# Four stores in a row, then four loads, in place of one store and one load in turn

## The diff under test

`LAG = 2` becomes `GROUP = 4`. SP now issues the stores of four chunks, each once its sums are there, and then four loads, each once the store four chunks back has landed. For sample n the loads of chunk numbers k = 0 to 11 bring chunks k + 4 of sample n + 1, and those of k = 12 to 15 bring chunks k - 12 of sample n + 2.

```diff
-    LAG = 2
+    GROUP = 4
...
-                for k in range(CHUNKS):
-                    sp.wait_ge(chunk_added[k], added)
-                    sp.dma_start(out_v[:, bass.ds(n, 1), :, k * CHUNK:(k + 1) * CHUNK],
-                                 xs[:, slot(r, k)]).then_inc(chunk_stored[k], DONE)
-                    if first <= k < end:
-                        m, q = divmod(k - LAG, CHUNKS)
+                for g in range(0, CHUNKS, GROUP):
+                    for k in range(g, g + GROUP):
+                        sp.wait_ge(chunk_added[k], added)
+                        sp.dma_start(out_v[:, bass.ds(n, 1), :, k * CHUNK:(k + 1) * CHUNK],
+                                     xs[:, slot(r, k)]).then_inc(chunk_stored[k], DONE)
+                    for k in range(max(g, first), min(g + GROUP, end)):
+                        m, q = divmod(k - GROUP, CHUNKS)
                         sp.wait_ge(chunk_stored[q], dma_ends[m + 1])
-                        up, q = divmod(k - LAG + SLOTS, CHUNKS)
+                        up, q = divmod(k - GROUP + SLOTS, CHUNKS)
                         load(n + up, (r + up) % ROUND, q, dma_ends[up])
...
-            stores_and_loads(0, 0, first=LAG)
+            stores_and_loads(0, 0, first=GROUP)
...
-                stores_and_loads(n, n % ROUND, end=min(CHUNKS, TOTAL - SLOTS + LAG - n * CHUNKS))
+                stores_and_loads(n, n % ROUND, end=min(CHUNKS, TOTAL - SLOTS + GROUP - n * CHUNKS))
```

## The computation

```python
xf = x.reshape(n, c, h * w)
logits = jnp.einsum('ncs,c->ns', xf, w1) + b1
attn = jax.nn.softmax(logits, axis=-1)
pooled = jnp.einsum('ncs,ns->nc', xf, attn)
ctx = jnp.einsum('oc,nc->no', w2, pooled) + b2
return x + ctx[:, :, None, None]
```

## Baseline

| quantity | value |
|---|---|
| median of 3 runs (lowest, highest) | 1466.2 us (1465.23, 1480.53) |
| profiled execution: own time, span | 1481.94 us, 1480.0 us |
| busy: TensorE, VectorE, ScalarE | 71%, 63%, 56% of the span |
| bytes read and written in HBM | 268.70 MB and 268.44 MB, 363 GB/s over the span |
| share of the large transfers' queue in the time of 16 DMA engines | 98.4% |
| chain that ended last | DMA 86% of the span, stores of `out` alone 85% |
| logits matmul (L208), four to a chunk | 653 ns mean |
| exponentials of a chunk (L250) | 1112 ns mean |
| store of a chunk, load of a chunk: issue to landing | 17.4 us, 15.6 us median |

### Its profile

One profiled execution on the slowest core, in us unless ns is written; L12 is line 12 of the kernel. 1 busy time (PEld: TensorE's weight loads), 2 busy tenths in 40 slices (PEclk: granted clock), 3 DMA queues, 4 the chain that ended last, 5 costly groups with the idle time before them and its releaser, 6 DMA issues.

```text
span 1480.0 us, 9724 instructions
## 1 busy us (share of the span) xinstructions
PE 1054.3 (71%) x2204; PEld 432.9 (29%) x2204; DVE 939.1 (63%) x1701; ACT 828.7 (56%) x1025; POOL 0.7 (0%) x6
## 2 busy tenths in 40 slices
PE   9897778787777776677776677766667666666650
PEld 4443233233333232232222222322223222222220
DVE  6987777777767756565655565666555556555570
ACT  2396757666667656555455465554554555545552
POOL 0000000000000000000000000000000000000000
PEclk9999999999999999988899898899998999999975
DMA  9889999999999999999999999999999999999989
GB/s 361 327 325 420 418 420 420 421 420 420 421 420 420 420 390 361 336 347 341 334 340 329 331 354 348 355 343 325 340 327 337 340 332 331 342 338 335 331 317 394
DMA packets 140551, 537.65 MB, mean 363 GB/s; under 512 B 8912, under 2 KB 9168, under 8 KB 140496
## 3 DMA queue, kind: packets, MB, share of 16 engines
q1 hardware_dynamic: 139952, 536.91, 98.4%
q10 hardware_dynamic: 544, 0.26, 0.1%
HBM read 268.70 MB, written 268.44 MB: 363 GB/s over the span
## 4 chain that ended last, share of the span: by engine, by line
DMA 86%; DVE 5%; SPq 3%; issue 1%; PE 1%; ACT 1%; ACTq 0%; DVEq 0%
DMA out_dram<-xs 85%; DVE products L308 3%; SPq L141 2%; DMA xs<-in_x_dram 2%; DVE logits L301 2%; ACT xs L262 1%; PE logits L208 1%; PE mapped L219 0%; SPq L152 0%; ACTq L49 0%; SPq L171 0%; ACT weights L256 0%; DVE w2T L295 0%; SPq L135 0%; DVE weighted L321 0%
## 5 line engine op out<-in xcount | busy, mean ns | idle before, releaser
L208 PE MATMUL logits<-xs,neg_w 128*128 128x512 f32 x2048 | 1029.2, 653 | 336.9 <-DMA xs<-in_x_dram 296.7
L208 PEld LDWEIGHTS logits<-xs,neg_w 128*128 128x128 f32 x2048 | 407.7, 208 | 945.5 <-issue 845.6
L301 DVE TENSOR_SCALAR_CACHE_REDUCE logits<-logits,neg_b 128x1024 f32<-128x1024 f32 x256 | 330.8, 1292 | 462.7 <-PE logits L208 462.7
L308 DVE SCALAR_TENSOR_TENSOR products<-xs,exps 128x1024 f32<-128x1024 f32 x512 | 605.0, 1221 | 9.7 <-issue 9.7
L250 ACT ACTIVATE exps<-logits,neg_max 128x1024 f32<-128x1024 f32 x256 | 284.7, 1112 | 519.2 <-DVE logits L301 519.2
L262 ACT ACTIVATE xs<-xs,context 128x1024 f32<-128x1024 f32 x496 | 538.9, 1136 | 38.0 <-DVE context L333 38.0
L219 PE MATMUL mapped<-pooled,w2T 128*128 128x1 f32 x128 | 21.8, 292 | 42.3 <-DVE weighted L321 42.3
L250 ACT ACTIVATION_READ_ACCUMULATOR exps<-logits,neg_max 128x1 f32 x256 | 49.3, 193 | 0.0
L308 DVE DVE_READ_ACCUMULATOR products<-xs,exps 128x1 f32 x512 | 42.6, 83 | 0.0
L256 ACT ACTIVATE weights<-neg_max,neg_top 128x16 f32<-128x16 f32 x16 | 4.9, 308 | 64.4 <-DVE neg_top L316 64.4
L219 PEld LDWEIGHTS mapped<-pooled,w2T 128*128 128x128 f32 x128 | 21.2, 250 | 54.4 <-issue 54.4
(11 more groups left out here) (13 smaller groups left out, 4.9 us busy)
## 6 DMA issues: line engine op xcount, KB each, us to landing
out_dram<-xs SPq DMA_DIRECT2D x256, 1024.0 KB, 17.4
xs<-in_x_dram SPq DMA_DIRECT2D x255, 1024.0 KB, 15.6
xs<-in_x_dram SPq DMA_DIRECT2D x2, 512.0 KB, 6.1
xs<-in_L_conv_w_dram ACTq DMA_DIRECT2D x1, 256.0 KB, 3.3
w_cols<-in_L_conv_w_dram SPq DMA_DIRECT2D x1, 1.0 KB, 2.6
neg_b<-in_L_conv_b_dram SPq DMA_DIRECT2D x1, 0.5 KB, 3.3
b_cols<-in_L_conv_b_dram ACTq DMA_DIRECT2D x1, 1.0 KB, 2.9
```

The lines of the kernel that those rows point to most:

```text
L208: last = nc.tensor.matmul(logits[:, buf, part], neg_w1[:, h, :], xs[:, slot(r, k), h, part], start=(h == 0), stop=(h == HALVES - 1))
L301: nc.vector.tensor_scalar(y, y, neg_b1[:, 0:1], None, ALU.add, ALU.min, accum_out=neg_max[:, r, k:k + 1]).then_inc(min_ready, 1)
L308: last = nc.vector.scalar_tensor_tensor(out=products[:, k % EXP_BUFS, h, :], in0=xs[:, slot(r, k), h, :], scalar=1.0, in1=exps[:, k % EXP_ ...
```

## Forecast, written ahead of the run

The prediction took the transfers to bound the kernel: 1390 us for them with the first wait, plus 140 us at the borders, made 1530 us. It predicted 1525 us, with a range of 1430 to 1610.

## On the chip

The edit cost 15.4% of the run time.

The changed kernel takes 1696.7 us (median; 1691.06 to 1700.24), against 1470.06 us (1460.72 to 1483.65) for the kernel before on the same chip: 1.154 times the time before, with a 95% interval of 1.150 to 1.158. The profiled execution has a span of 1694.0 us.

The account below looks back on a forecast made before the run.

Parts of the forecast that it names:

- the lead of the loads: Between a load and the store behind its exponentials on ScalarE: falls from 14 transfers to 5, about 13 us.
- 0 to 3 us lost in a group: Groups inside a sample: sum time and 2 to 4 us lateness use up the 13 us lead, losing 0 to 3 us.
- 7.3 us to its sum: From a load's landing to its sum: matmuls 2.6, minimum 1.3, exponentials 1.1, two additions 2.3 us.
- the matmul term: On TensorE, between a load's landing and its sum: four matmuls for a chunk, 2.6 us.
- 8 to 11 us on each of 15 borders: Where one sample ends and the next begins: 8 to 11 us lost each time, 120 to 165 us in all.
- the cover of a sample's last load: At the end of a sample: falls from 12 transfers to 8, by some 10 us.
- the first four sums: At the start of a new sample: they come 3.7 us apart with no loads between.
- Long runs of one direction go at 393 GB/s, a base of 1390 us: All 538 MB at about the final stores' rate: some 1370 us, about 1390 with the first wait, gaining 75 us.

## Looking back

### Why the prediction was wrong in size and right in direction

**The main cause, shown.** The kernel is 15% slower because the change closes a loop: SP issues four loads only after the fourth store of a row; that store waits for additions which ScalarE makes only after the exponentials of the first three chunks that the preceding four loads bring. From loads to loads this takes 26.5 us on average, while the eight transfers take 20 us where the queue stays full (a store and a load in turn, 5.0 us a pair at 420 GB/s). It needs both halves of the change. With only the lag changed (a store and a load in turn, each load into the place of the store four back) the kernel took 1339 us, with only the rows (four stores, then four loads, into the places of the stores two back) 1375 us, with both 1697 us; and with both kept, moving only ScalarE's additions three chunks further ahead brought it to 1425 us. In one span out of four, at the border of a sample, the loop runs through TensorE's order instead (below).

**That the lead of the loads is what counts: right.** The lead is how many transfers a load is issued ahead of the store that waits for its exponentials. The forecast said that it falls from 14 to 5 (counted again: from 13 to 5) and that this costs more than any gain in rate.

**"0 to 3 us lost in a group", counted as "little": the step that failed.** In the forecast's sum, 1390 us of transfers and 140 us at the borders of the samples, the other groups stood at nothing. The runs show 6.5 us lost in each of the 58 rows of loads, 26.5 less 20, some 380 us; the kernel with the lag alone is 358 us faster. The mechanism was the forecast's own, a load that comes too late for the store that needs it. Two things in its size were wrong.

First, the forecast's terms do not make nothing. The fourth store of a row needs the third of the four loads before it. That load lands some 5.0 us after the first (two transfers at 420 GB/s), waits 2.4 us behind the others on VectorE (2 x (3.7 - 2.5)) and was to take 7.3 us to its sum: 14.7 us from the first landing to the fourth store. With 0.6 us from that store to the next loads and 7.7 us until the first of these has landed, the loop takes 23.0 us, as an estimate: 3.0 us too long, 174 us over 58 rows. (The lead of five transfers, 13 us, counts the load's own; from its landing four are left, 10 us.)

Second, the matmul term was mis-sized: 2.6 us forecast for the logits of a chunk, 6.5 measured for the first chunk of a row. In the trace 18.5 us pass from the first landing to the fourth store (852.2 to 870.7), 3.8 more than 14.7, and the matmul term explains them; VectorE's 3.5 us to a chunk were near the 3.7 forecast. The 2.6 us were four times 653 ns. But a chunk's four matmuls leave eight records in the profile (2048 for 256 chunks), and 653 ns is the mean of a record; the table ahead of the prediction puts the two together wrongly. With the clock at 2.4 GHz the eight take 3.7 us. The rest is the clock: TensorE had idled and began at 1.2 GHz.

**The clock.** It was not in the forecast. With extra matmuls that keep TensorE busy the time fell only from 1697 to 1673 us. But they kept the clock up in only some of the loops and delayed the first loads after the start by 31 us. Where the clock held, the loop was 2.9 us shorter, 23.9 us. So the clock makes some 2.9 of the 6.8 us lost in such a loop; its price in the whole run stays open.

**"8 to 11 us on each of 15 borders": near in size, by another path.** The forecast put nearly all the loss there. In the changed kernel a span with a border is 27.7 us long on average and loses 7.7 us, the others lose 6.1. The forecast named the cover of a sample's last load and the first four sums. The trace shows the context waiting for TensorE, which works out the logits of the next sample's first chunk before it: that load stood 11 transfers ahead of the sample's first store and now stands 4 ahead. VectorE waited 140.8 us in all for the context's matmuls, 22.8 us before the change. Moving ScalarE's additions ahead leaves this path as it was: a sample then took 87 us in place of the 80 that its 32 transfers take at 420 GB/s, with 336 GB/s at the border and 413 before it.

**Long runs of one direction go at 393 GB/s, a base of 1390 us: the number near, the reason not borne out.** Rows of four with the lag of two took 1375 us, but one store and one load in turn, with the lag of four, were faster still, at 1339 us. What the kernel before loses after 518 us does not come from taking turns: with its order kept and its queue run dry once a sample it moved 420 GB/s between the drains and took 1388 us. So the change did have a gain to bring, 98 us by the rows and 134 us by the lag, and the loop took it and 227 us more. Why the rate falls in a queue that never runs dry was not found.

### What to carry to other kernels

Before grouping or delaying issues on one queue, write down for every store of a group, and for the first store of the next sample, which load it needs through every engine's program order, TensorE's too, and count the transfers between. Add up the whole way round, from loads to loads, and price each engine in the state that it will be in there: here TensorE began at half its clock after each wait. Two changes that each help can close a loop together, so try each alone before both, and do not take the sum of their gains for granted. And where a queue is full but its rate falls in the course of the run, see whether a short drain brings the rate back before building anything on the lower rate.

### What the runs showed of the hardware that was not expected

- The mix of loads and stores on one core moves 419 to 420 GB/s in windows of 55 us, and the same order can fall to 343 with the DMA engines as busy (share 0.99). With the queue run dry once a sample the higher rate came back between the drains. The Trainium skill, "DMA: Bandwidth & Descriptors", "Where 436 GB/s comes from", gives 435 GB/s as the ceiling of the ports, under which the 420 stays, and some 358 GB/s as the limit of HBM for a core, which these runs exceed with traffic that is all to and from HBM.
- Added waits of SP, 162 us in all over 14 borders, made the kernel 5.5% faster.
- TensorE's clock, at 0.5 when a loop began, made the logits of its first chunk 6.5 us long in place of 3.7, and the loop 26.8 us in place of 23.9. Extra matmuls against it brought only 24 us in the whole kernel, since they kept the clock up in only some of the loops and delayed the start.
